# Graph attention on one core: singly fetched table rows addressed in bytes, ten to a chunk instead of eight

### Which function is being tuned?

```python
# x: 6250 nodes x 128; send, recv: 206,250 edges in order of recv (each node also has a loop edge)
wn_out = node[send] @ W_lin + b_lin
e_ij = leaky_relu(concat([node[recv], node[send]]) @ W_att + b_att)     # slope 0.2
a_ij = e_ij @ w_alpha
alpha = softmax of a_ij over the edges of each receiver
n_i = segment_sum(alpha[:, None] * wn_out, recv)
x = layernorm(x + elu(n_i))
```

### What was edited?

With `ROWS_EACH` 10 in place of 8, a stretch is 13 chunks in place of 16. Chunks 12, 25, ..., 402 have a unit that SyncE fetches (31 units, 3968 rows), where chunks 15, 31, ..., 399 had one (25 units, 3200 rows); the last chunk of each stretch issues eight rows. Addresses are loaded in every second chunk, twenty at once (eight for the last chunk of a stretch), 7 loads for a unit in place of 16. Table and destination are seen as bytes, and DVE multiplies the row numbers by 1028 in place of 257.

```diff
--- before.py
+++ after.py
@@ -6,6 +6,7 @@
 F32 = mybir.dt.float32
 BF16 = mybir.dt.bfloat16
 I32 = mybir.dt.int32
+U8 = mybir.dt.uint8
 ALU = mybir.AluOpType
 ACT = mybir.ActivationFunctionType
 AX_X = mybir.AxisListType.X
@@ -101,7 +102,9 @@
     LANE_RING = 4
 
 
-    ROWS_EACH = 8
+    ROWS_EACH = 10
+    ROWS_LOADED = 2 * ROWS_EACH
+    ROW_BYTES = R * 4
     ROW_CHUNKS = -(-UNIT // ROWS_EACH)
     RING_S = 2
     COUNTS_S = 4
@@ -174,7 +177,7 @@
     TABLE_LAST = [24]
 
     table = nc.dram_tensor("qv_table", [(NB + 1) * P, R], F32, kind="Internal").ap()
-    flat_table = table.rearrange("n r -> (n r)")
+    flat_table = table.rearrange("n r -> (n r)").bitcast(U8)
     pads_dram = nc.dram_tensor("pads", [P, PC], F32, kind="Internal").ap()
     sorted_dram = [nc.dram_tensor(f"windows{s}", [WINDOWS, UNIT], F32, kind="Internal").ap() for s in range(OPEN)]
     lanes_dram = [nc.dram_tensor(f"lane_list{s}", [P * W], BF16, kind="Internal").ap() for s in range(SETS)]
@@ -548,34 +551,36 @@
                     sp.dma_start(keys[PADS_FROM:PADS_FROM + PROWS, PAD_AT, :],
                                  pads_dram[:].rearrange("p c -> (p c)").rearrange("(q w) -> q w", w=W)).then_inc(pads_in, 16)
 
-            def fetch_rows(k):
+            def fetch_rows(k, starts):
 
                 n = k // ROW_CHUNKS
                 if n not in single_of:
-                    return
+                    return starts
                 s, row = place(single_of[n])
                 first = k % ROW_CHUNKS * ROWS_EACH
                 if first == 0:
                     sp.wait_ge(single_ready, s + 1)
                     if n >= RING_S:
                         sp.wait_ge(high_sums_done, single_of[n - RING_S] + 1)
-                for r in range(first, min(first + ROWS_EACH, UNIT), 8):
+                if first % ROWS_LOADED == 0:
                     starts = nc.values_load_multi_w_load_instructions(
-                        single_at[row:row + 1, s % 2, r:r + 8], engines=(mybir.EngineType.SP,), min_val=0,
-                        max_val=(PAD_ROW + P - 1) * R,
-                        skip_runtime_bounds_check_because="they are rows of the table, times the length of a row")[1]
-                    for i in range(8):
-                        sp.dma_start(single_rows[r + i:r + i + 1, n % RING_S, :],
-                                     flat_table[bass.ds(starts[i], R)].rearrange("(a r) -> a r", a=1)
-                                     ).then_inc(fetched_in(n)[0], 16)
+                        single_at[row:row + 1, s % 2, first:min(first + ROWS_LOADED, UNIT)], engines=(mybir.EngineType.SP,),
+                        min_val=0, max_val=(PAD_ROW + P - 1) * ROW_BYTES,
+                        skip_runtime_bounds_check_because="they are rows of the table, times the bytes of a row")[1]
+                for r in range(first, min(first + ROWS_EACH, UNIT)):
+                    sp.dma_start(single_rows[r:r + 1, n % RING_S, :].bitcast(U8),
+                                 flat_table[bass.ds(starts[r % ROWS_LOADED], ROW_BYTES)].rearrange("(a r) -> a r", a=1)
+                                 ).then_inc(fetched_in(n)[0], 16)
+                return starts
 
             sp.wait_ge(qv_stored[0], 16 * (PAIRS - PAIRS // 2))
             sp.wait_ge(qv_stored[1], 16 * (PAIRS // 2))
             sp.wait_ge(pad_rows_stored, 16)
+            starts = None
             for k in range(NCH):
                 lanes_of(k)
                 besides(k)
-                fetch_rows(k)
+                starts = fetch_rows(k, starts)
 
             for first, end in BATCHES:
                 last = min(end * BY, NB - LAST_V)
@@ -1228,7 +1233,7 @@
                     v.tensor_scalar(single_at[0:NO, s % 2, :], kept_i[0:NO, (PER - 1) * UNIT:PER * UNIT], (1 << SENDER_BITS) - 1,
                                     None, ALU.bitwise_and).then_inc(single_found, 1)
                     dve.wait_ge(single_found, s + 1)
-                    v.tensor_scalar(single_at[0:NO, s % 2, :], single_at[0:NO, s % 2, :], float(R), None,
+                    v.tensor_scalar(single_at[0:NO, s % 2, :], single_at[0:NO, s % 2, :], float(ROW_BYTES), None,
                                     ALU.mult).then_inc(single_ready, 1)
                 else:
                     dve.wait_ge(aside_out, aside_no["rows", s])
@@ -1240,7 +1245,7 @@
                     dve.wait_ge(lanes_made, s + 3)
                     v.tensor_tensor(lane_rows[:], lane_rows[:], bits[:], ALU.add).then_inc(lanes_ready, 1)
                     dve.wait_ge(*fetched_in(max(n for k, n in single_no.items() if place(k)[0] == s - 2)))
-                    v.tensor_scalar(single_at[:, s % 2, :], kept_i[:, (PER - 1) * UNIT:PER * UNIT], float(R), None,
+                    v.tensor_scalar(single_at[:, s % 2, :], kept_i[:, (PER - 1) * UNIT:PER * UNIT], float(ROW_BYTES), None,
                                     ALU.mult).then_inc(single_ready, 1)
 
             def columns_of(s):
```

### What does the profiler show before the change?

How to read it: one execution, slowest core, us unless ns; L and a number is a source line. 1 busy time by engine, 2 the same in 40 slices (tenths; PEclk the granted TensorE clock), 3 DMA queues, 4 the chain that set the end, 5 groups by cost and what they waited for, 6 DMA issues and landing times.

```text
span 2302.9 us, 62793 instructions
## 1 busy us (share of the span) xinstructions
PE 1790.7 (78%) x11498; PEld 1460.1 (63%) x11705; DVE 1753.5 (76%) x5214; ACT 1463.3 (64%) x4913; POOL 1626.4 (71%) x1670
## 2 busy tenths in 40 slices
PE   4658788877878888887878787878888788787770
PEld 2337676766667666766666666666666666666660
DVE  9849887877789787786888787878766666666667
ACT  2327687876667666665666666666666666666665
POOL 2067777777777777777777777777777777777760
PEclk9769999999999999998999999999899999999995
DMA  3145555555455555554555555555555555555541
GB/s 120 60 113 136 133 136 131 132 128 140 127 134 131 134 132 133 132 136 127 131 131 130 127 136 134 132 131 129 132 138 135 135 134 135 133 135 134 132 111 56
DMA packets 165719, 294.14 MB, mean 128 GB/s; under 512 B 40002, under 2 KB 110014, under 8 KB 165329
## 3 DMA queue, kind: packets, MB, share of 16 engines
q0 software_dynamic: 78864, 216.03, 36.8%
q1 hardware_dynamic: 85733, 73.82, 13.0%
q10 hardware_dynamic: 732, 0.27, 0.1%
HBM read 278.95 MB, written 11.02 MB: 126 GB/s over the span
## 4 chain that ended last, share of the span: by engine, by line
POOL 22%; issue 12%; PE 10%; DMA 7%; DVE 3%; DVEq 1%; ACT 0%; POOLq 0%; ACTq 0%
POOL rows L650 22%; DMA rows<-qv_table,senders 7%; PE masked_ps L977 3%; PE hidden_ps L966 2%; PE turned_ps L992 2%; PE hidden_ps L964 2%; PE turned_ps L984 1%; DVE sums L1579 1%; DVE spare L1670 0%; DVE leaky L1535 0%; PE masked_ps L976 0%; DVEq L1579 0%; DVE x_sb L1665 0%; ACT x_sb L853 0%; DVE sums L1655 0%
## 5 line engine op out<-in xcount | busy, mean ns | idle before, releaser
L650 POOL DMA_INDIRECT rows<-qv_table,senders x1635 | 1598.4, 978 | 498.3 <-issue 465.7
L964 PE MATMUL hidden_ps<-identf,rows 128*128 128x128 f32 x1635 | 466.4, 285 | 311.4 <-DMA rows<-qv_table,senders 298.6
L1579 DVE SCALAR_TENSOR_TENSOR sums<-sums,shrink,turned_ps 128x129 f32 x1660 | 571.2, 344 | 81.3 <-issue 26.9
L992 PEld LDWEIGHTS turned_ps<-rows,spare 128*128 128x128 f32 x3270 | 439.0, 192 | 299.8 <-ACT spare L777 212.4
L762 ACT ACTIVATE spare<-masked_ps,peaks 128x128 f32<-128x128 f32 x1660 | 472.8, 368 | 218.6 <-DVE peaks L1557 216.9
L966 PE MATMUL hidden_ps<-onehotT,p_unit 128*128 128x128 f32 x3320 | 602.4, 284 | 0.0
L1542 DVE TENSOR_REDUCE lows<-masked_ps 128x4 f32<-128x512 f32 x415 | 285.8, 689 | 401.2 <-PE masked_ps L977 399.6
L966 PEld LDWEIGHTS hidden_ps<-onehotT,p_unit 128*128 128x128 f32 x3320 | 531.7, 201 | 0.9 <-issue 0.9
L992 PE MATMUL turned_ps<-rows,spare 128*128 128x129 f32 x3270 | 473.0, 279 | 60.8 <-DVE sums L1579 54.6
L752 ACT ACTIVATE sloped<-hidden_ps 128x512 f32<-128x512 f32 x415 | 249.2, 600 | 345.7 <-PE hidden_ps L966 342.6
L964 PEld LDWEIGHTS hidden_ps<-identf,rows 128*128 128x128 f32 x1635 | 239.2, 146 | 356.2 <-issue 332.1
(11 more groups left out here) (201 smaller groups left out, 865.6 us busy)
## 6 DMA issues: line engine op xcount, KB each, us to landing
lanes_all<-lane_list SPq DMA_DIRECT2D x415, 128.0 KB
single_rows<-qv_table SPq DMA_DIRECT2D x3200, 1.0 KB
rows<-qv_table,senders POOLq DMA_INDIRECT x1635
qv_table<-rows SPq DMA_DIRECT2D x24, 257.0 KB, 2.7
out<-x_sb SPq DMA_DIRECT2D x1, 1344.0 KB
out<-x_sb SPq DMA_DIRECT2D x1, 896.0 KB
kept<-windows SPq DMA_DIRECT2D x3, 208.0 KB
out<-x_sb SPq DMA_DIRECT2D x1, 448.0 KB
```

The source lines that it names most:

```text
L650: g.indirect_dma_start(out=rows[:, k % U, c, :], out_offset=None, in_=table, in_offset=bass.IndirectOffsetOnAxis(ap=senders[:, s % 2, c * ...
L964: t.matmul(whole[:, unit], rows_at_unit(k, c)[:, 0:F], identf[:], is_transpose=True, start=True, stop=False, skip_group_check=True)
L992: mm = t.matmul(unit_sums_ps[:, c, :], weights[:, k % 2, c * P:(c + 1) * P], rows_at_unit(k, c)[:, F:R], start=True, stop=True)
L1579: v.scalar_tensor_tensor(out=at, in0=at, scalar=shrink[:, k % 4, i:i + 1], in1=unit_sums_ps[:, i, :], op0=ALU.mult, op1=ALU.add).then_inc( ...
```

### How long did it take before?

| | before |
|---|---|
| time, median of 3 runs | 2300.74 us (2300.04 to 2301.32) |
| span of the profiled execution | 2302.9 us |
| PE busy | 1790.7 us (78%) |
| DVE busy | 1753.5 us (76%) |
| POOL busy | 1626.4 us (71%) |
| ACT busy | 1463.3 us (64%) |
| indirect DMAs issued by POOL (L650) | 1635 |
| single-row DMAs issued by SyncE (L568) | 3200, 1.0 KB each |
| chain that ended last | POOL 22%; issue 12%; PE 10%; DMA 7%; DVE 3% |

### What was expected?

GpSimd's indirect DMAs were taken to bound the loop; six units less at 1.25 us save 7.5 us, little of it lost, SyncE's added work being covered by its waiting: 2293.5 us, range 2288 to 2325.

### What happened to the run time?

About level: a run takes 0.27% less time than it did.

| | before | after |
|---|---|---|
| time, median | 2301.32 us (2300.04 to 2303.70, 7 runs) | 2295.26 us (2292.06 to 2299.08, 7 runs) |
| ratio of the times, 95% interval | | 0.9973 (0.9963 to 0.9982) |
| span of the profiled execution | 2302.9 us | 2293.2 us |
| indirect DMAs issued by POOL | 1635, 1598.4 us busy | 1629, 1589.4 us busy |
| idle of POOL just before them | 498.3 us | 496.6 us |

The kernel after is 6.2 us faster (4.1 to 8.5 by the interval). The first view of after is GpSimd's line between 300 and 2250 us, durations in ns (minimum, median, maximum), and what ended the idle time before it; it answers to the earlier trace rows.

A forecast was written before the change was run, and what follows sets the result against it.

The forecast's parts named there:

- GpSimd's pace: In the loop, GpSimd's indirect DMAs set the pace at 1.25 us a unit; six units less save 7.5 us.
- waiting for ring space: GpSimd in the loop was taken to wait only 31 us for places in its ring of rows.
- SyncE would keep up: SyncE's fetching of single rows stays ahead of the loop, its 229 us of waiting covering the added work.
- 0.03 us back for addresses in bytes: Between SyncE's row DMAs, one small register step less saves 0.03 us a row, about 120 us over 3968 rows.
- the slow case that the forecast named: Loads cost in proportion to addresses, bytes save nothing: SyncE's chunk takes 5.5 us, time nears 2400 us; slower had chance 0.21.
- its 0.51 us: SyncE's cost for each of ten rows in the slow case, within a chunk of 0.4 + 10 x 0.51 = 5.5 us.
- 2320: End time in us near which the slow case would leave the kernel if bytes saved one step per row.
- The cost of a load: SyncE's address loads fall from 400 to 217: 165 us go at fixed 0.9 us, about 70 if longer ones cost half more.
- SyncE's work grows by 20 to 120 us: SyncE's net growth from 768 added rows (307 us), fewer loads and byte addresses, covered by its 229 us of waiting.
- the 4.7 of the forecast: SyncE's time for a chunk with ten rows, about 4.7 us, under GpSimd's 4.9 us.

### Why was the prediction right, and which of its steps were off?

**The main cause is GpSimd's pace.** The forecast was that GpSimd's indirect DMAs set the pace of the loop, 1.25 us each, and that six fewer are worth 7.5 us: 2293.5 us. Measured were 2295.26 us (6.2 us less than before) and, in a second measurement, a ratio of 0.9961 (9.0 us less). With the addresses in bytes in both, ten rows a chunk and 1629 of GpSimd's DMAs took 7.0 us less than eight rows and 1635 (2292.48 and 2299.45 us on one chip). With GpSimd also fetching the 31 units that SyncE fetches, the kernel took 2331.42 us: 32.5 us more than one with 25 fewer of GpSimd's DMAs (2298.92 us on the same chip). The page shows it in GpSimd's line, before and after:

```profile
L650 POOL DMA_INDIRECT rows<-qv_table,senders x1635 | 1598.4, 978 | 498.3 <-issue 465.7
```

```profile
L655 POOL DMA_INDIRECT rows<-qv_table,senders x1629 | 1589.4, 976 | 496.6 <-issue 467.6
```

Busy and idle together fell by 9.0 + 1.7 = 10.7 us, and the span fell by 9.7. Six units at 0.946 + 0.30 us are 7.5 us of it; the other 3 us are the DMAs' mean duration, 978 to 976 ns over 1629 of them. The forecast had no term for that, and the gain came out at 6.2 us in one measurement and at 9.0 in the other: that 2293.5 us lies within 2 us of the measured time is in part luck.

**One reading behind it was wrong, and the truth is stronger.** The forecast took 31 us of GpSimd's idle time, which the profile puts down to PE, as waiting for ring space. These gaps are 0.305 us each, like the gap before every other indirect DMA, and in the whole trace the longest is 0.317 us before and 0.322 after. So GpSimd did not wait at all between its first indirect DMA and its last. Before, its 1635 DMAs with the gaps ahead of them are 2096.7 us of the 2106.7 us from the first to the end of the last, and its few other DMAs fill the rest: the loop lasts as long as GpSimd's DMAs take, although POOL has only 22% of the chain that ended last.

**That SyncE would keep up was right, and it hung on the byte form.** The forecast gave each row 0.03 us back for addresses in bytes. The term was mis-sized: one register instruction (ALU_OP) between two DMAs went, and the pitch from row to row fell from 0.392 to 0.322 us, 0.07 us a row or 278 us over 3968 rows, about what the 768 added rows cost at the old pitch (301 us). With the rows in f32 elements and all else as after, the kernel took 2344.08 us against 2303.38 before: SyncE's wait for the ring of lanes was 26 us in place of 228, the lists of lanes came late, and SyncE set the pace. So the slow case that the forecast named, with SyncE setting the pace because the byte form saves nothing, was real. For it the forecast gave 2400 us, with loads that cost in proportion to their addresses; they cost less than that, 1.9 times for 2.5 times the addresses. Its sum was off as well: 768 rows at its 0.51 us, less the 229 us of waiting, are 163 us, which gives 2464 us, and 0.03 us less for each of 3968 rows gives 2345, not 2320.

**The cost of a load was mis-sized.** The forecast had a load of twenty cost between 1 and 1.5 times one of eight. From its start to the next DMA, one of eight takes 0.90 us before, an ALU_OP included, and one of twenty 1.52 after, without one, 1.7 times; the instruction alone takes 0.73 and 1.42 us, 1.9 times. The error on the rows outweighs it: the forecast was that SyncE's work grows by 20 to 120 us and eats into its waiting. By medians, rows and loads took 3200 x 0.392 + 400 x 0.90 = 1614 us before and 3968 x 0.322 + 186 x 1.52 + 31 x 0.83 = 1586 us after, 28 us less. A chunk of ten rows takes SyncE 4.36 us, not the 4.7 of the forecast, and its wait for the lanes stayed, 228.7 and 228.4 us. Loading ten addresses in every chunk in place of twenty in every second, with all else as after, took 2451.72 us: half of those loads took 2.33 us each.

**What was not foreseen: the byte form with eight rows is itself a little faster than before,** by 4.6 us (ratio 0.9980, 0.9970 to 0.9989) and, on another chip, by 2.5 us (0.9989, 0.9978 to 1.0000, which reaches no gain at all), though GpSimd's count is the same 1635. The forecast had no term for it. Its page row has the same idle time and shorter DMAs:

```profile
L655 POOL DMA_INDIRECT rows<-qv_table,senders x1635 | 1591.6, 973 | 498.4 <-issue 459.7
```

That is 1598.4 - 1591.6 = 6.8 us less, in one execution each; the second profile of that kernel has 1591.9. One thing that makes such a DMA longer than 0.946 us can be read in the timeline of before:

```profile
1182.06 0.95 POOL L650 DMA_INDIRECT rows<-qv_table,senders  x1 [0.30 <-issue]
1184.51 0.47 DVE L1529 TENSOR_SCALAR onehotT<-lanes_all,part_f 128x512 f32<-128x512 bf16 x1
1184.59 1.21 POOL L650 DMA_INDIRECT rows<-qv_table,senders  x1 [0.30 <-issue]
1186.10 0.95 POOL L650 DMA_INDIRECT rows<-qv_table,senders  x1 [0.30 <-issue]
1189.75 0.48 DVE L1529 TENSOR_SCALAR onehotT<-lanes_all,part_f 128x512 f32<-128x512 bf16 x1
1189.85 1.20 POOL L650 DMA_INDIRECT rows<-qv_table,senders  x1 [0.30 <-issue]
```

The two DMAs that begin 0.1 us behind the start of DVE's TENSOR_SCALAR take 1.20 us, the others shown 0.95. Between 300 and 2250 us of that trace, 97 DMAs begin within 0.2 us behind such a start and take 1.14 us on average, 25 begin 0.2 to 0.3 us behind and take 1.06, and 29 begin later under it and take 0.96. Of the 47 us that all DMAs of this stretch take beyond 0.946 us each, 32 stand on those that overlap a TENSOR_SCALAR of this line; the rest has other reasons. With byte addresses and eight rows 95 begin within 0.3 us behind a start, in place of 122, and the two figures are 41 and 28 us (97, 41 and 27 in the second profile). So about two thirds of the saving stands on DMAs that meet this TENSOR_SCALAR. In the kernel after, whose SyncE waits as little as before's (228 us, against 462 with byte addresses and eight rows), 123 DMAs begin within 0.3 us behind a start. That the lighter SyncE is what shifts them was not shown: no run moved DVE's step alone. The Trainium skill's page "SBUF — State Buffer", section "SBUF: two separate sides", says that while DVE runs an operation in a mode that takes both of its SBUF ports, GpSimd is locked out of the pair that they share and cannot write the descriptors of its DMAs. The trace agrees as far as it goes, with 0.25 us more for a DMA that begins 0.1 us behind the start of a TENSOR_SCALAR of 0.48 us; that this TENSOR_SCALAR runs in such a mode no run here shows.

The same page of the Trainium skill goes on that a DMA issued from the sync or scalar queue runs at full speed beside such an operation of DVE. The trace of before agrees for the time in the queue: the 284 of SyncE's row DMAs that begin under this TENSOR_SCALAR have a median of 228 ns, and so have the others.

### What carries over to other kernels?

Where one queue's fixed cost per DMA sets the pace, a unit moved to another queue is worth that queue's full pitch (here 1.25 us), for as long as the other queue's spare time lasts; read that spare time from its waits, and count the register instructions of each issue, not only the DMAs. One ALU instruction between the DMAs of a queue decided here between a ratio to before of 0.9973 (2295 us) and one of 1.0177 (2344 us). To see whether an engine waits, look at the longest gap and not at the named releaser: gaps that are all of one length, 0.305 us here, are part of the engine's own pitch. Measure a load of registers at the size and place that will be used: ten at once cost up to 2.33 us where twenty cost 1.42.

### What did the runs show of the hardware?

- One register instruction (ALU_OP) ahead of a DMA in SyncE's queue costs 0.07 us: the median pitch is 0.392 us with it and 0.322 us without, with eight rows a chunk as with ten. The ALU_OP itself takes 33 ns.
- A load of addresses from SBUF into SyncE's registers took 0.73 us for eight, 1.42 us for twenty, 1.16 us for ten that begin at a multiple of 80 bytes into the row of addresses, and 2.33 us for ten that begin 40 bytes behind one. Neither the count alone nor a fixed cost with a price per address gives these; what does is open.
- An indirect DMA of GpSimd took 0.946 us at the median, with 0.305 us from its end to the next one. It took 1.14 us on average when it began within 0.2 us behind the start of DVE's TENSOR_SCALAR from bf16 to f32, and 0.96 us when it began 0.3 us or more behind (before, 97 and 29 DMAs).
- A DMA of one row of 1028 bytes took SyncE's queue 228 ns to issue whether its operands were declared 257 f32 numbers or 1028 bytes.
